# Cross-attention: turned softmax rows in two buffers, values weighed one head behind the turns

## The diff under test

A second buffer for the turned rows is laid into the room of x; even heads use it, odd heads the old one. Weighing of head h-1 now follows the turns of head h. Who copies which turned group is dealt anew: for heads 0 to 3 ScalarE copies three of four (two for head 0) and VectorE the rest, now behind its masks; for heads 4 to 7 VectorE copies three and ScalarE one. ScalarE's copy of the first group's output and its split of the next context block move back accordingly. As x's room is overwritten, x is loaded a second time once head 6 of the last half has been weighed, and GpSimd waits for that before it adds a bias to x.

```diff
--- before.py
+++ after.py
@@ -190,7 +190,7 @@
         slots_ = kb(0, 18, QW)
         sp_ = [slots_[:, 2 + NQ * j:2 + NQ * j + NQ, :] for j in range(HPC)] \
             + [slots_[:, 0:4 * NQ, :].rearrange("p (c i) k -> p i c k", i=HPC)[:, i, :, :] for i in range(HPC)]
-        pT = kb(120, NKEY, P)
+        pT = [x[:, :, :].rearrange("p b (c s) -> p (b c) s", s=P), kb(120, NKEY, P)]
         wo = kb(40, KC, D)
         cx = [xn[:, 2 * i:2 * i + 2, :].rearrange("p a (k t) -> p (a k) t", t=BLK) for i in range(2)]
         vv = kb(128, NKEY, DHALF)
@@ -277,7 +277,7 @@
         stats_ready, var_ready, std_ready = sem("stats_ready"), sem("var_ready"), sem("std_ready")
         xn_ready, xnT_psum = sem("xn_ready"), sem("xnT_psum")
         xnT_act, xnT_dve = sem("xnT_act"), sem("xnT_dve")
-        x_biased = sem("x_biased")
+        x_biased, x_room_free = sem("x_biased"), sem("x_room_free")
 
         fold_ready, w_hi_ready, wk_split, wv_split = sem("fold_ready"), sem("w_hi_ready"), sem("wk_split"), sem("wv_split")
         q_ready, q_evac = sem("q_ready"), sem("q_evac")
@@ -346,8 +346,8 @@
         KBANK = (0, 1, 4, 5, 4, 5, 4, 5)
         VBANK = (2, 3, 6, 7, 6, 7, 6, 7)
         TBANK = [(4, 5, 7)[i % 3] for i in range(4 * HH)]
-        ACT_TURNS = [(1, 2, 3)] * HPC + [(), (), (3,), (3,)]
-        DVE_TURNS = [(0,)] * HPC + [(0, 1, 2, 3), (0, 1, 2, 3), (0, 1, 2), (0, 1, 2)]
+        ACT_TURNS = [(0, 1)] + [(0, 1, 2)] * (NQ - 1) + [(3,)] * HPC
+        DVE_TURNS = [(2, 3)] + [(3,)] * (NQ - 1) + [(0, 1, 2)] * HPC
         NEGM_AT = (1, 2, 2, 2, 3, 4, 4, 4)
 
         XT_BANK = [(0, 1, 2, 3), (0, 1, 2, 3), (4, 5, 6, 7), (0, 1, 2, 3), (0, 1, 2, 3), (0, 1, 3, 4)]
@@ -421,6 +421,10 @@
             sp.dma_start(wqkv, io["wqkv"]).then_inc(wqkv_loaded, 16)
             sp.dma_start(bqkv, io["b_qkv"].to_broadcast([P, 3 * D])).then_inc(wqkv_loaded, 16)
 
+            sp.wait_ge(x_room_free, 1)
+            for t in range(B):
+                sp.dma_start(x[:, t, :], io["x"][t]).then_inc(x_loaded[t], 16)
+
             sp.wait_ge(wo_ready, B)
             sp.dma_start(wout, io["wout"]).then_inc(wout_loaded, 16)
             sp.dma_start(w2s[0], io["w2_0"][0]).then_inc(w0_loaded[0], 16)
@@ -525,6 +529,8 @@
 
                 pool.wait_ge(xn_ready, B * n)
                 for t in range(B):
+                    if n == 1:
+                        pool.wait_ge(x_loaded[t], 32)
                     nc.gpsimd.tensor_tensor(x[:, t, :], x[:, t, :], rows_b[:, stage, :], ALU.add)\
                         .then_inc(x_biased, 1)
 
@@ -754,7 +760,7 @@
                     for g in ACT_TURNS[h]:
 
                         act.wait_ge(p_transposed, 4 * H * b + 4 * (HH * half + h) + g + 1)
-                        nc.scalar.activation(pT[:, 4 * g:4 * g + 4, :], ps[:, TBANK[4 * h + g], :], ACT.Copy)\
+                        nc.scalar.activation(pT[h % 2][:, 4 * g:4 * g + 4, :], ps[:, TBANK[4 * h + g], :], ACT.Copy)\
                             .then_inc(pT_act, 1)
 
                 def o_copy(half, group):
@@ -778,12 +784,12 @@
                     for h in range(HH):
                         if h + 1 < HH and h != NQ - 1:
                             exp_row(half, h + 1)
-                        if h == HPC:
-                            o_copy(half, 0)
                         pT_copies(half, h)
                         if h == NQ - 1:
                             exp_row(half, h + 1)
-                        if ahead and h == HPC + 1:
+                        if h == HPC:
+                            o_copy(half, 0)
+                        if ahead and h == HPC + 2:
                             context(b, n0 + NBLK + 1)
                     o_copy(half, 1)
                     if ahead:
@@ -1151,7 +1157,7 @@
                     for g in DVE_TURNS[h]:
 
                         dve.wait_ge(p_transposed, 4 * H * b + 4 * (HH * half + h) + g + 1)
-                        nc.vector.tensor_copy(pT[:, 4 * g:4 * g + 4, :],
+                        nc.vector.tensor_copy(pT[h % 2][:, 4 * g:4 * g + 4, :],
                                               ps[:, TBANK[4 * h + g], :].rearrange("p (c s) -> p c s", s=S))\
                             .then_inc(pT_dve, 1)
 
@@ -1214,11 +1220,11 @@
                             masked_max(half, 1, h, (0,))
                         if h == NQ - 1:
                             negate(half, 1, 0, 1)
-                        pT_copies(half, h)
                         if h < NQ:
                             masked_max(half, 1, h, (1, 2, 3))
                         if h == NQ - 1:
                             negate(half, 1, 1, HPC)
+                        pT_copies(half, h)
                     if half == 1 and ahead:
                         ctx_sum(b, NH)
                         ctx_sum(b, NH + 1)
@@ -1761,10 +1767,12 @@
                             pe.wait_ge(signal, per_half * (2 * b + half) + count)
                         r = c % 4
                         ins = nc.tensor.matmul(ps[DH * r:DH * r + DH, 6, S * j:S * j + S],
-                                               vv[:, c, DH * h:DH * h + DH], pT[:, c, :],
+                                               vv[:, c, DH * h:DH * h + DH], pT[h % 2][:, c, :],
                                                start=c < 4, stop=c >= NKEY - 4)
                     if j == HPC - 1:
                         ins.then_inc(o_ready, 1)
+                    elif last and half == 1 and h == HH - 2:
+                        ins.then_inc(x_room_free, 1)
 
                 def turn(half, h):
                     if h == 0:
@@ -1797,8 +1805,8 @@
                     scores(half, 1, 0)
                     for h in range(HH):
                         turn(half, h)
-                        if h + 1 < HH:
-                            weigh(half, h)
+                        if h >= 1:
+                            weigh(half, h - 1)
                         if h + 1 < NQ:
                             scores(half, 1, h + 1)
                         elif ahead and h + 1 == NQ:
```

## The computation

```python
q = _split_heads(Q @ W_q.T + b_q)      # Q: normalised x, 4 x 128 x 512, 16 heads of 32
k = _split_heads(K @ W_k.T + b_k)      # K, V: ctx_1024, 4 x 2048 x 512
v = _split_heads(V @ W_v.T + b_v)
scores = jnp.einsum('bhqd,bhkd->bhqk', q, k) * scale
scores = jnp.where(mask == 0, -jnp.inf, scores)
attn = jax.nn.softmax(scores, axis=-1)
out = jnp.einsum('bhqk,bhkd->bhqd', attn, v)
...
return out @ W_o.T + b_o               # then added to x
```

## Where the time went without the edit

| what | value |
|---|---|
| median of 3 runs | 1414.82 us (1413.09 to 1416.41) |
| the profiled execution: its time, its span | 1416.65 us, 1414.9 us |
| TensorE matmuls, busy | 1346.5 us, 95% of the span |
| VectorE, busy | 800.5 us, 57% |
| ScalarE, busy | 667.9 us, 47% |
| granted TensorE clock, mean | 0.983 |
| turns (L1779), first and last start | 80.3 us, 707.2 us |
| TensorE weight loads of the turns, idle just before them, from 70 to 716 us | 36.4 us |
| TensorE weight loads of the weighing (L1763), the same | 29.0 us |

### Profiler output for the unedited kernel

The page is one execution under the profiler, slowest core; times in us unless marked ns, Lnnn a source line. Parts: engine busy times, 40 slices in busy tenths (PEclk is TensorE's granted clock), DMA queues, the critical chain, the costliest instruction groups (busy, mean ns, idle before and its releaser), DMA issues.

```text
span 1414.9 us, 27146 instructions
## 1 busy us (share of the span) xinstructions
PE 1346.5 (95%) x10566; PEld 1080.4 (76%) x10566; DVE 800.5 (57%) x1736; ACT 667.9 (47%) x1163; POOL 378.9 (27%) x278
## 2 busy tenths in 40 slices
PE   7999989999899999999999889988999999999998
PEld 4979879797797978889644446853468789999996
DVE  3674656746566467754747654574854334444445
ACT  4373542735436364452615643432244446666663
POOL 3412213131130312215033036730026730000021
PEclk9999999999999999999999989999999999999999
DMA  6212112111120212201320321102075369999993
GB/s 236 76 31 62 45 62 75 47 61 31 63 89 32 64 43 79 72 16 61 142 104 1 123 120 60 60 8 112 0 285 87 120 219 356 369 360 356 359 372 126
DMA packets 35984, 176.30 MB, mean 125 GB/s; under 512 B 8929, under 2 KB 9105, under 8 KB 27554
## 3 DMA queue, kind: packets, MB, share of 16 engines
q1 hardware_dynamic: 32930, 166.59, 33.0%
q0 software_dynamic: 2944, 8.17, 1.6%
HBM read 160.55 MB, written 14.20 MB: 124 GB/s over the span
## 4 chain that ended last, share of the span: by engine, by line
PE 39%; DVE 4%; POOL 3%; ACT 3%; issue 2%; DMA 0%; POOLq 0%; ACTq 0%; DVEq 0%
PE ps L1656 20%; PE ps L1689 16%; ACT arena L830 1%; POOL arena L686 1%; PE ps L1664 1%; DVE dU_lo L1613 1%; PE ps L2129 1%; POOL slot_rows L663 0%; PE ps L1779 0%; POOL u_lo L623 0%; POOL x L600 0%; DVE amax L1294 0%; DVE arena L1288 0%; DVE stats L1077 0%; ACT xnT L703 0%
## 5 line engine op out<-in xcount | busy, mean ns | idle before, releaser
L538 POOL TENSOR_TENSOR c_lo<-xn,c_hi 128x1024 fp32r<-128x1024 f32 x64 | 157.1, 2458 | 486.3 <-ACT c_hi L733 486.3
L1656 PE MATMUL ps<-arena 128*128 128x128 f32 (+4 forms) x1680 | 214.5, 299 | 4.8 <-DVE arena L1288 2.7
L1656 PEld LDWEIGHTS ps<-arena 128*128 128x128 f32 (+3 forms) x1680 | 175.4, 179 | 37.7 <-issue 24.2
L1689 PE MATMUL ps<-wv_hi,c_hi 128*128 128x256 f32 x512 | 149.6, 292 | 6.6 <-issue 6.6
L1689 PE MATMUL ps<-wv_lo,c_hi 128*128 128x256 f32 x512 | 146.3, 286 | 0.0
L1689 PE MATMUL ps<-wv_hi,c_lo 128*128 128x256 f32 x512 | 146.2, 286 | 0.0
L1779 PE MATMUL ps<-ident,arena 128*128 128x128 f32 x1024 | 136.2, 279 | 7.8 <-DVE arena L1154 6.1
L1170 DVE CUSTOM_DVE_ANT_0 arena<-ps,arena,mx 128x512 f32<-128x512 f32 x192 | 135.4, 747 | 7.0 <-issue 7.0
L1779 PEld LDWEIGHTS ps<-ident,arena 128*128 128x128 f32 x1024 | 109.8, 141 | 36.4 <-DVE arena L1154 13.4
L1613 DVE TENSOR_TENSOR dU_lo<-arena,dU_hi 128x1024 fp32r<-128x1024 f32 x76 | 88.0, 1220 | 83.7 <-ACT dU_hi L1026 83.7
L750 ACT ACTIVATE arena<-arena,negm 128x2048 f32<-128x2048 f32 x64 | 127.9, 1999 | 11.9 <-DVE negm L1180 11.9
(11 more groups left out here) (291 smaller groups left out, 2635.8 us busy)
## 6 DMA issues: line engine op xcount, KB each, us to landing
arena<-in_m SPq DMA_DIRECT2D x42, 2048.0 KB, 7.9
xn<-in_ctx SPq DMA_DIRECT2D x64, 512.0 KB, 3.5
arena<-in_w SPq DMA_DIRECT2D x8, 1024.0 KB, 7.1
y_rows<-arena SPq DMA_DIRECT2D x1, 7680.0 KB, 36.8
arena<-in_mask SPq DMA_DIRECT2D x4, 1024.0 KB, 4.9
y_rows<-arena SPq DMA_DIRECT2D x16, 256.0 KB, 7.5
arena<-in_wqkv SPq DMA_DIRECT2D x1, 3072.0 KB, 12.9
arena<-in_wm SPq DMA_DIRECT2D x1, 2048.0 KB, 7.3
```

Source lines behind the costliest of these rows:

```text
L538: nc.gpsimd.tensor_tensor(c_lo[:, n % 2, :, :], cx[n % 2], c_hi[:, n % 2, :, :].bitcast(F32), ALU.subtract)\
L1656: return nc.tensor.matmul(out, lhsT, rhs, start=(k == 0), stop=(k == n - 1))
L1689: ins = nc.tensor.matmul(out, x_(k), y_(k), start=start and k == 0 and i == 0, stop=stop and k == chunks - 1 and i == 2)
```

## On the chip

Run time went down by 1.5%.

The kernel after takes 1392.92 us (median of 5 runs, 1392.42 to 1397.14), beside 1414.92 us for the kernel before in the same comparison: 22.0 us less, ratio 0.9847, 95% interval 0.9826 to 0.9869. The profiled execution of the kernel after took 1396.76 us and spans 1395.0 us.

The account below looks back on a forecast made before the run. The prediction saw no engine full: a TensorE-VectorE loop bounds heads 0 to 3, ScalarE heads 4 to 7 after the change. Saving 3.3 us a half, times eight, 26 us, plus 2 us charged: 1414.8 - 26 + 2 = 1391 us, range 1384 to 1402.

Parts of the forecast that it names:

- Heads 0 to 3: Loop of scores and masks: VectorE's copy moves into its idle time, 4.1 us a step, step 3's scores 1.4 us sooner.
- The turns of head 4: Stretch up to these turns: 2.4 us sooner, 1.4 us from the steps, 1 us from head 3's turns free of buffer wait.
- Heads 4 to 7: Up to the last weighing: ScalarE sets about 2.8 us a head, some 12.4 us instead of 13.3 us, 0.9 us saved.
- The second load of x: End of the last half: reload with GpSimd's additions behind it, mostly hidden behind the output projection, charged 2 us.
- The way to a slower kernel: ScalarE's copies for heads 1-3 stall turns, 1 us a half; x's reload costs 4 us: 1427 us; chance of slower 0.04.

## Review

### Why the prediction was right, and where a step missed

The main cause of the 22.0 us: VectorE's copy of a turned group no longer stands between the masks that TensorE's next scores wait for, so each of the three steps from scores to scores in a half is 0.6 us shorter (3.64, 4.11 and 4.12 us instead of 4.24, 4.72 and 4.73 us), and the turns of head 3 no longer wait for such a copy (0.63 us less from these turns to the weighing behind them). It takes both parts of the change for that: the lag, that is the values weighed one head behind the turns out of a second buffer, and the new deal, that is who copies which turned group and when. With the two buffers, the lag and the second load alone the kernel gained about 4 us (1412.36 beside 1416.51 us); with the new deal and order of the copies alone it lost 26.5 us (1443.03 us); together they gained 22.0 us (1392.92 beside 1414.92 us). With everything after the change but VectorE's copies of heads 0 to 3 back in their old place and group, it took 1412.90 us, 20 us more than the whole change. The reason is a loop between TensorE and VectorE: scores, four masks, next scores. A copy between the masks lengthens it (4.73 us a head); the copy can go behind the masks only if nothing ahead of the next scores needs it, and without the lag the weighing does (5.1 us a head). With both the loop takes 4.1 us.

- **Heads 0 to 3.** The prediction took VectorE's copy of about 0.65 us out of the loop, 4.1 us instead of 4.56 us a step, so the last scores 1.4 us sooner. The mechanism is right and its size was too small: 1.8 us. The 4.56 us was the mean of a first step of 4.24 us and two of 4.72 and 4.73 us, and all three lost the 0.6 us that the copy took. The first became 3.64 us; that a weighing left it gave nothing, for with the two buffers and the lag, but the copies as before, it still took 4.24 us.
- **The turns of head 4.** Forecast to come 2.4 us sooner; they came 2.56 us sooner (17.73 us after the first scores, instead of 20.29 us). The sum is right, its two terms less so: 1.4 us for the steps measured 1.8 us, and the other 1 us, for the turns of head 3 free of the wait for a buffer, measured 0.74 us (5.86 us instead of 6.60 us from the last scores to the turns of head 4). In this stretch TensorE's matmul rows now show no idle time.
- **Heads 4 to 7: the step that failed.** The prediction said that ScalarE, with an exponential of 2.2 us and a copy of 0.6 us, would set 2.8 us a head, and 0.9 us would be saved. It measured 0.06 us (13.30 to 13.24 us). TensorE itself needs 3.04 us a head: 2.03 us from the turns to the weighing, 1.01 us from the weighing to the next turns. With ScalarE's copies there given to VectorE nothing moved (13.24 us). The step left TensorE's own work out. The stalls did go: from turns to turns 3.53, 3.59 and 3.21 us became 2.98, 3.04 and 3.04 us, 1.3 us in all. But the lag carried one weighing of 1.0 us over from heads 0 to 3 into this stretch, and its end became longer by about as much as the stalls had cost (4.18 us instead of 2.97 us from the turns of head 7 to its weighing). The loop is 2.62 us shorter in this half instead of 3.3 us; over all eight halves it is 20.8 us instead of 26 us.
- **The second load of x.** Charged with 2 us. Alone it cost nothing that can be told from none (ratio 0.9997, 0.9985 to 1.0009), and in the profile of the kernel after 0.43 us are lost at the output projection. The charge was too high. The time, 1392.92 us, came within 2 us of the forecast 1391 us partly by luck: a gain and a cost were both sized too large. The loops and the projection alone would give 20.4 us; in the two profiled executions the whole difference is 19.9 us, with a granted clock that rose and fell at other places, and the 22.0 us is that of the medians.
- **The way to a slower kernel.** It was that ScalarE's three copies behind each exponential for heads 1 to 3 would hold a bank and stall the turns. This did not happen: the turns of heads 1 to 3 wait for no copy. Only the turns of head 0, of which ScalarE copies two groups, wait once in each half, 0.6 us at most and 4.9 us in all, and that costs nothing that can be seen: the step around it ends on VectorE's masks, for which TensorE then waits another 0.17 us.

### What to carry to other kernels

When two engines pass one buffer back and forth, look for what stands between the answer and the next question; work that has slack belongs behind it. Moving it there is only free if no in-order consumer needs it ahead of the next question, so the consumer's lag and the producer's order have to change together: either alone may gain little or lose. And when a wait is removed, add up the engine's own work in the stretch from start-to-start distances before crediting the next engine as the limit.

### What the runs showed of the hardware

**The clock can fall behind a stall.** With the new deal alone, TensorE stalled for the weighing of head 3, and the granted clock (the number behind the five engines' busy times) fell in the key block that followed:

```profile
458.00:460.20 2.20, 1.00 (x13) 0.80 (x14) 1.11 (x4) 2.20 (x3) 0.00 (x0) 1.00 0.00 0
460.20:462.50 2.30, 2.30 (x13) 2.30 (x13) 0.00 (x0) 0.57 (x2) 0.00 (x0) 0.52 0.03 7
```

```profile
687.77 5.12 POOL L534 TENSOR_TENSOR x<-x,rows_b 128x512 f32<-128x512 f32 x4 [41.87 <-DMA x<-in_x]
...
688.71 0.61 DVE L1247 TENSOR_TENSOR xnT<-arena,b_v 128x256 f32<-128x256 f32 x1
```

VectorE's addition took 0.61 us here and 0.88 us with the second load alone, 0.42 us in the kernel before, where GpSimd was writing a memset at that time (710.69 to 712.49) and adding nothing. Later, at 695.47, a tensor_scalar that otherwise takes 0.55 us took 1.19 us beside a memset of GpSimd from 694.58 to 696.38. The Trainium skill (SBUF — State Buffer, section SBUF: two separate sides) says that the two engines share one pair of ports as an exclusive lock, and that a VectorE operation with two inputs in SBUF contends with a GpSimd operation that reads SBUF, not with one that only writes it. VectorE's addition agrees: it has two such inputs and took 0.42 us beside a memset, 0.61 us beside additions. This is where the second load costs something in this profile, if only tenths of a microsecond: GpSimd's memsets now come behind its additions and so beside the tensor_scalar. With the second load alone they ended at 715.26 us, ahead of the tensor_scalar at 718.50 us, which took 0.55 us.
